# Attention between two FFNs: the value matmuls of a head pair in three bursts of 16 passes instead of six of 8

**Profiler page.** One profiled execution on the slowest core, in us unless ns is written; L12 is line 12 of the kernel. 1 busy time (PEld: TensorE's weight loads), 2 busy tenths in 40 slices (PEclk: granted clock), 3 DMA queues, 4 the chain that ended last, 5 costly groups with the idle time before them and its releaser, 6 DMA issues. The chain is left out here.

```text
span 1383.6 us, 29418 instructions
## 1 busy us (share of the span) xinstructions
PE 1263.4 (91%) x9584; PEld 524.8 (38%) x9584; DVE 1114.2 (81%) x1937; ACT 907.2 (66%) x1879; POOL 296.4 (21%) x520
## 2 busy tenths in 40 slices
PE   4599999999979999999989999999868999999996
PEld 2122222222245555554565555555642222222222
DVE  6899999999876777777734777776668999999997
ACT  3189999988845555555533555555325999998894
POOL 4300000002003333333312333333232000000100
PEclk9689999999979999999999999999977999999998
DMA  4611122452110000000000000000043212236322
GB/s 104 209 45 55 52 62 66 93 81 78 32 35 18 18 18 18 18 18 18 18 18 18 18 18 18 18 16 1 1 137 104 63 52 54 59 77 102 71 55 61
DMA packets 53797, 69.85 MB, mean 50 GB/s; under 512 B 21264, under 2 KB 31440, under 8 KB 53712
## 3 DMA queue, kind: packets, MB, share of 16 engines
q1 hardware_dynamic: 53712, 68.75, 20.2%
HBM read 37.79 MB, written 22.54 MB: 44 GB/s over the span
## 5 line engine op out<-in xcount | busy, mean ns | idle before, releaser
L920 DVE TENSOR_REDUCE neg_max<-ps 128x1 f32<-128x1024 f32 x512 | 591.6, 1217 | 26.0 <-PE ps L1194 24.0
L756 ACT ACTIVATE arena<-ps 128x512 f32<-128x512 f32 x1024 | 545.4, 597 | 86.2 <-PE ps L1209 74.0
L1209 PE MATMUL ps<-arena 50*128 50x512 bf16 x1024 | 324.2, 389 | 15.9 <-ACT arena L756 9.9
L992 DVE TENSOR_REDUCE a_neg_max<-ps 128x1 f32<-128x129 f32 (+7 forms) x256 | 193.5, 756 | 166.3 <-PE ps L1332 164.0
L1225 PE MATMUL ps<-arena 128*32 128x256 f32 (+1 forms) x3584 | 317.3, 426 | 8.5 <-ACT arena L756 3.1
L1194 PE MATMUL ps<-arena 48*128 48x512 bf16 x1024 | 299.3, 398 | 15.0 <-DVE neg_max L920 14.0
L591 POOL TENSOR_SCALAR arena<-arena,a_rsum 128x128 f32<-128x128 f32 (+7 forms) x256 | 192.1, 750 | 416.0 <-DVE a_rsum L998 415.6
L676 ACT ACTIVATE arena<-ps,a_neg_max 128x129 f32<-128x129 f32 (+7 forms) x256 | 189.7, 741 | 73.3 <-DVE a_neg_max L992 72.8
L684 ACT ACTIVATE arena<-ps 128x128 f32<-128x128 f32 (+1 forms) x192 | 87.2, 454 | 203.8 <-PE ps L1345 203.8
L1326 PE MATMUL ps<-arena 64*128 64x321 f32 (+7 forms) x512 | 194.7, 459 | 11.7 <-ACT arena L676 9.5
L1328 PE MATMUL ps<-arena 64*128 64x128 f32 (+6 forms) x512 | 198.0, 467 | 0.0
(11 more groups left out here) (117 smaller groups left out, 850.4 us busy)
## 6 DMA issues: line engine op xcount, KB each, us to landing
arena<-stack_dram SPq DMA_DIRECT2D x128, 192.0 KB, 3.3
stack_dram<-arena SPq DMA_DIRECT2D x48, 256.0 KB, 3.6
o_dram<-arena SPq DMA_DIRECT2D x32, 256.0 KB, 2.1
arena<-arena SPq DMA_DIRECT2D x32, 256.0 KB, 3.4
arena<-o_dram SPq DMA_DIRECT2D x30, 256.0 KB, 4.2
arena<-max_dram SPq DMA_DIRECT2D x256, 1.0 KB
x<-in_L_attn_x SPq DMA_DIRECT2D x2, 512.0 KB, 5.1
max_dram<-max_T SPq DMA_DIRECT2D x64, 8.0 KB, 1.6
```

What stands on the lines that cost most here:

```text
L756: nc.scalar.activation(probs[:, t, :], ps[:, EXP_BANK[t], :], ACT.Exp, scale=F_SCALE).then_inc(probs_ready, 1)
L920: nc.vector.tensor_reduce(neg_max[:, g, t:t + 1], ps[:, bank:bank + 2, :].rearrange("p a b -> p (a b)"), AX, ALU.max, negate=True).then_in ...
L992: nc.vector.tensor_reduce(a_neg_max[:, t:t + 1], a_region(t), AX, ALU.max, negate=True).then_inc(a_max, 1)
L1209: ins = nc.tensor.matmul(ps[:, bank, :], stack[rows, g, 1, kt * P:(kt + 1) * P], stack[rows, g, 0, h * HALF:(h + 1) * HALF], start=True, s ...
```

**Timings so far.**

| | before |
|---|---|
| median of 3 runs | 1378.02 us (1377.71 to 1382.98) |
| span of the profiled execution | 1383.6 us |
| TensorE matmuls busy | 1263.4 us, 91% |
| VectorE busy | 1114.2 us, 81% |
| ScalarE busy | 907.2 us, 66% |
| GpSimd busy | 296.4 us, 21% |
| value matmuls (L1361), 768 records | 144.2 us busy |
| VectorE row maxima of the attention (L992) | 193.5 us busy |
| ScalarE exponentials of the attention (L676) | 189.7 us busy |

**Computes.**

```python
x = x + 0.5 * ffn(layernorm(x))      # 2 x 1024 x 128, f32
x = x + attention(layernorm(x))
x = x + 0.5 * ffn(layernorm(x))

def attention(x):                    # 16 heads of 64, one shared key = value head
    q  = (x @ Wq) * 64 ** -0.5       # per head
    kv = concat([null_kv, x @ Wkv])  # 1 + 1024 keys
    sim  = q @ kv.T                  # causal
    attn = softmax(sim)
    return (attn @ kv) @ Wout
```

**Modification.** The value matmuls of a pair are the same, in the same order. Parts 0 and 1 of the lower half, which stood in steps 0 and 1 of the next pair, both stand in step 1. Parts 0 to 3 of the upper half, which stood in steps 4, 5, 8 and 12, stand in steps 5 (parts 0 and 1) and 10 (parts 2 and 3). In the pair at which the batches change, they stood in steps 4, 5, 8 and 9 and stand in steps 5 and 9. VectorE's copy of the upper half follows the last part, and so is issued in step 11 rather than 13.

```diff
-        V0_STEPS = (0, 1)
+        V0_PARTS = {1: (0, 1)}
         Q_STEPS = (3, 6)
-        V1_STEPS = (4, 5, 8, 12)
-        V1_TURN = (4, 5, 8, 9)
+        V1_PARTS = {5: (0, 1), 10: (2, 3)}
+        V1_PARTS_TURN = {5: (0, 1), 9: (2, 3)}
...
-                            if t - 1 == V0_STEPS[-1] and not (first and k == 0):
+                            if t - 1 == max(V0_PARTS) and not (first and k == 0):
                                 o_evac(pg - 1, before[1], 0)
...
-                            if t - 1 == (V1_TURN if turn else V1_STEPS)[-1] and not (first and k == 0):
+                            if t - 1 == max(V1_PARTS_TURN if turn else V1_PARTS) and not (first and k == 0):
                                 o_evac(pg - 1, before[1], 1)
...
-                            if t in V0_STEPS and not (first and k == 0):
-                                if first and t == V0_STEPS[0]:
+                            if t in V0_PARTS and not (first and k == 0):
+                                if first:
                                     pe.wait_ge(av_ready, 2)
-                                if switch and k == 1 and t == V0_STEPS[0]:
+                                if switch and k == 1:
                                     pe.wait_ge(x_ready, 2 * B + 2 * b)
-                                a_values(pg - 1, bb, 0, 2 * pg, V0_STEPS.index(t))
+                                for part in V0_PARTS[t]:
+                                    a_values(pg - 1, bb, 0, 2 * pg, part)
...
-                            upper = V1_TURN if turn else V1_STEPS
+                            upper = V1_PARTS_TURN if turn else V1_PARTS
                             if t in upper and not (first and k == 0):
-                                a_values(pg - 1, bb, 1, 2 * pg + 1, upper.index(t))
+                                for part in upper[t]:
+                                    a_values(pg - 1, bb, 1, 2 * pg + 1, part)
```

**Outcome.** The kernel now needs 0.9% more time.

| | before | after |
|---|---|---|
| median of 6 runs | 1378.67 us (1376.62 to 1384.55) | 1392.65 us (1388.53 to 1396.14) |
| ratio, 95% interval | | 1.009, 1.0067 to 1.0113 |
| span of the profiled execution | 1383.6 us | 1392.7 us |
| one regular pair of the attention | 33.86 us | 34.79 us |

A forecast was written before the change was run, and what follows sets the result against it. TensorE was taken to set the attention's pace. New waits of 1.6 us, less 0.6 returned and 0.4 saved, gave 0.6 us a pair, 9 us over 15 pairs, shaded to 8: 1386 us, range 1373 to 1393.

The forecast's parts named there:

- TensorE sets the pace, and the other engines have room except in steps 8 to 15: In the attention, TensorE was held to be busy 32.97 of 33.90 us in one pair's stretch, at full granted clock.
- Three merged bursts save about 0.4 us a pair: At three of six value bursts the change of shape goes, claimed to save about 0.15 us a burst.
- A wait of 0.8 us before step 9: With step 8 emptied, step 9's scores could start at about 625.7 us but need step 7's exponentials, ending at 626.46.
- A wait of 0.5 us before step 13: With step 12 emptied, step 13's scores come 0.8 us earlier, against step 11's exponentials ending at 634.34: about 0.5 us.
- A wait of 0.3 us in steps 0 and 1: Without the burst in step 0, step 1's scores wait for step 15's exponentials and the copy behind them, about 0.3 us.
- The early copy of the upper half delays the maximum of step 12: VectorE's copy, issued in step 11, was claimed to delay step 12's maximum; no separate size was given.
- 0.4 us of the old wait in step 11 come back, and 0.2 us of others: The larger burst in step 10 was to cover step 11's wait of 0.40 us; some 0.2 us of other waits return.
- the first term of the sum: New waits in a pair where bursts no longer cover them, put at 1.6 us together.
- the pair at the change of batches loses less: The turn pair was claimed to lose less than the others, so the loss of 9 us was shaded to 8.
- The other side of the forecast: Waits overlap with slack returning before the pair ends; only 0.4 us a pair is left, 6 us faster, 1372 us.

**Why the forecast of a slower kernel was right, and where its sum was off.**

The main cause: the value bursts in steps 8 and 12 of a pair had been what TensorE did while it waited for ScalarE's exponentials, and the change took them away from there. TensorE now stands 0.81 us before the scores of step 9 and 0.66 us before those of step 13, where it did not stand before. With only the upper half's last two parts (and VectorE's copy behind them) moved, from steps 8 and 12 into step 10, a pair of heads, of which the attention has 16, took 34.73 us instead of 33.86, 0.87 of the 0.93 us that the whole change costs; with only the part in step 8 moved to step 10, it took 34.30. The 13 regular pairs together grew by 11.8 us, beside a measured ratio of 1.009 (1.0067 to 1.0113), some 12.4 us. (A step's length is the time from its last score matmul to that of the next step.)

- *TensorE sets the pace, and the other engines have room except in steps 8 to 15.* Right in the main. The same order of matmuls, 0.4 us less busy, took 0.93 us longer; what grew were TensorE's gaps, the waits for the exponentials above all (19.3 us in 480 us of the attention, where there were 5.6). But steps 0 and 1 had no room either: TensorE stood 0.35 us for VectorE's copies in step 0 before the change, and 0.54 us after.
- *Three merged bursts save about 0.4 us a pair.* Right, slightly low: two bursts in steps 4 and 5 took 1.87 us each from start to the next matmul, and the merged one 3.58 (621.25 to 624.83), so 0.16 us less; the other two merges, read in the same way, saved 0.16 and 0.15, together 0.47. The merge of the two bursts of steps 4 and 5, alone, made a pair 0.15 us shorter. The Trainium skill, page "TensorEngine Tiling (Array Packing)", section "Key Properties", says that changing the tiling mode drains TensorE; the trace agrees in so far as one burst less, and so fewer changes of shape, saved 0.15 to 0.16 us; that the saving is a drain is not shown.
- *A wait of 0.8 us before step 9.* Right: 0.81 us in the trace, 0.88 us by the step's length (2.00 us, where 2.78 - 1.66 = 1.12 would remain).
- *A wait of 0.5 us before step 13.* Too small: 0.66 us in the trace, 0.73 us by the length of step 12 (2.29 us, where 2.36 - 0.80 = 1.56 would remain). The trace of the kernel before already held the larger number: the burst in step 12 started at 633.67 and the exponential of step 11 ended at 634.34, which is 0.67 us, or 0.73 with the 0.06 us that pass from there to the scores (638.78 to 638.84 after the change). The earlier waits did not lengthen this one: from the last score matmul of step 11 to the end of its exponential it is 2.73 us before and after. The forecast read 0.5 where its own times give 0.67.
- *A wait of 0.3 us in steps 0 and 1.* About right: with the lower half's two bursts merged and nothing else changed, these steps grew by 0.22 us in spite of a saving of 0.15, so 0.37 us. The wait is split between the exponential and VectorE's copy of transposes.
- *The early copy of the upper half delays the maximum of step 12.* It does, by some 0.6 us, and step 13 became 0.15 us longer, but steps 14 and 15 together 0.51 us shorter, of which 0.19 us came back in steps 0 and 1. With the copy put back into step 13 a pair took 34.95 us instead of 34.79: the early copy is worth 0.16 us, and its absence from the crowded steps 13 to 15 is where the gain lies.
- *0.4 us of the old wait in step 11 come back, and 0.2 us of others.* The first is right: step 10 grew by 1.83 us for 2.30 us of added work, 0.47 us back. Of the others, a wait for VectorE's copies left step 15 and reappeared in step 0; what came back instead were the 0.16 us of the early copy, about as much.

The step that was off is the first term of the sum: new waits of 1.6 us, less returns of 0.6 and a saving of 0.4, gave 0.6 us a pair. Measured, the waits are 2.03 (0.88, 0.05 in step 9, 0.73 and 0.37), the returns 0.47 and 0.16, and the saving 0.47, which leaves 0.93 us. So the new waits were mis-sized by 0.4 us, half of it in the wait before step 13; returns and saving were within 0.1. The forecast therefore stood at 1386 us where 1392.65 were measured, 0.35 us inside the upper end of its range of 1373 to 1393. That it fell inside is in part luck, as single runs of the kernel after went from 1388.53 to 1396.14. That the pair at the change of batches loses less could not be told: it took 58.1 to 62.9 us in the traces of this study, and the granted clock in it differed from trace to trace.

The other side of the forecast, that the waits vanish in slack before the pair ends, did not come: TensorE had only 0.93 us of gaps in a pair of 34 us, and time lost in step 9 can only be made up where it would have waited later. That was the 0.47 us, and the 0.16 us of the earlier copy.

**What to carry to other kernels.**

When a pacing engine has free work to place, place it by where the engine would stand otherwise: lay out per step what the other engines must finish, and put each burst into the step before the longest latency. Fewer and longer bursts save 0.16 us each here, which is worth taking where the step that is emptied has no latency to hide (steps 4 and 5, 0.15 us gained) and not elsewhere (steps 8 and 12, 0.44 and 0.43 us lost net). The wait that an emptied step uncovers can be read off the old trace to the end: from the start of the burst there to the end of the exponential that the next scores need, plus the 0.05 to 0.06 us from that end to the scores. For steps 8 and 12 this gives 626.51 - 625.63 = 0.88 and 634.40 - 633.67 = 0.73 us, and both were measured. Putting two bursts into step 0 or step 10 moves other waits, so the steps behind have to be followed as well: with the lower half's two bursts in step 0 instead of step 1, steps 2 and 3 grew by 0.52 us.

**What the runs showed of the chip.**

In the pair in which the batches change, the granted clock of TensorE sometimes fell to its lower level, 1.2 GHz, although TensorE was busy all the time there (10.00 of 10.00 us). Before, view of busy time by window:

```profile
722.00:732.00 10.00, 10.00 (x42) 8.76 (x41) 0.00 (x0) 0.00 (x0) 0.00 (x0) 0.52 0.00 0
```

and its timeline of TensorE, the same 16 output matmuls at the lower and at the full level:

```profile
720.13 2.24 PE L1379 MATMUL ps<-wout,arena 128*128 128x128 f32 x14 [1.88 <-DVE x L1021]
...
723.45 3.78 PE L1379 MATMUL ps<-wout,arena 128*128 128x128 f32 x16
...
727.88 3.78 PE L1379 MATMUL ps<-wout,arena 128*128 128x128 f32 x16
...
732.01 2.05 PE L1379 MATMUL ps<-wout,arena 128*128 128x128 f32 x16
```

The clock fell shortly after TensorE had stood 1.88 us for VectorE. The kernel with one part moved out of step 8 had the same wait of 1.88 us, and its clock stayed full, by the same two views:

```profile
722.40 2.05 PE L1379 MATMUL ps<-wout,arena 128*128 128x128 f32 x16 [1.88 <-DVE x L1021]
```

```profile
724.00:734.00 10.00, 10.00 (x76) 8.54 (x74) 0.59 (x1) 0.00 (x0) 0.00 (x0) 1.00 0.00 0
```

This pair took 58.1 us there and 62.0 us in the kernel before. Nearly all of the stretch of 10 us above ran at the lower level; at the full one that work would take 5.4 us (an estimate from 3.78 against 2.05 us for the same matmuls), which is enough for the 4 us between the two pairs. In the three of the eight traces in which the clock stayed full this pair took 58.1 to 58.5 us, in the five in which it fell 59.9 to 62.9. The 4 us are a third of the effect of the change, so single runs and single spans can't tell the experiments apart; the regular pairs can, which had the full clock and repeated to 0.02 us. The Trainium skill, page "TensorE: Matmul & The Clock Gate", section "What's actually happening", says that the gate has two levels and follows recent activity; the two levels are those of the trace (3.78 against 2.05 us), and why the same wait led to a fall in one run and not in the other is left open here.
